# A context attention whose score tiles are handled in pairs of heads, with another order on VectorE

### What is the reference?

```python
q = query @ Wq.T + bq
k = key @ Wk.T + bk
v = value @ Wv.T + bv
q = q.reshape(B, T, NUM_HEADS, HEAD_DIM).transpose(0, 2, 1, 3)
...
scale = 1.0 / jnp.sqrt(jnp.asarray(HEAD_DIM, q.dtype))
scores = jnp.einsum('bhtd,bhsd->bhts', q, k) * scale
attn = jax.nn.softmax(scores, axis=-1)
ctx = jnp.einsum('bhts,bhsd->bhtd', attn, v)
ctx = ctx.transpose(0, 2, 1, 3).reshape(B, T, D_MODEL)
return ctx @ Wo.T + bo
```

### Which lines change?

Two heads share a score tile of two PSUM banks, and each copy, shift and exponential takes two heads (1024 elements a partition). Each maximum takes half of the columns of two heads (512 elements). The order on VectorE, which differed from step to step, becomes the same in all: the first pair's shift, the maxima (with the fold at c = 3), the heads (at c = 2), the second pair's shift. ScalarE's exponentials go one pair ahead of the last value tile and one behind it, as two and two heads did. The waits count pairs.

```diff
--- before.py
+++ after.py
@@ -1423,6 +1423,7 @@
     SCALE = 1.0 / math.sqrt(HD)
     KEYS, VALUES, SLOTS = 5, 12, 8
     HALF = CH // 2
+    PAIRS = HG // 2
     with ExitStack() as ctx:
         s = Space(nc, ctx, "context")
         w = {"k": ahead.staged_weight(0), "q": ahead.staged_weight(1), "v": ahead.w, "o": s.sb("wo", [P, DC, D])}
@@ -1449,7 +1450,7 @@
         bank = [s.ps(f"bank{n}", [P, CH]) for n in range(2)]
         spread = s.ps("spread", [P, HG, P])
         attended = s.ps("attended", [P, 2, P])
-        score = [s.ps(f"score{r}", [P, CH]) for r in range(HG)]
+        score = [s.ps(f"score{r}", [P, 2, CH]) for r in range(PAIRS)]
 
         loaded = s.sem("loaded")
         w_loaded = {"k": own.loaded["k"], "q": own.loaded["q"], "v": ahead.w_loaded, "o": s.sem("loaded_o")}
@@ -1504,20 +1505,20 @@
 
         def act_step(n):
             u, c = divmod(n, NCH)
-            exps = [("exp", *divmod(n - NCH - 1, NCH), r) for r in range(HG)] * (0 <= n - NCH - 1 < NU * NCH)
+            exps = [("exp", *divmod(n - NCH - 1, NCH), r) for r in range(PAIRS)] * (0 <= n - NCH - 1 < NU * NCH)
             minima = [(what, u - 1) for what in ("minima_out", "minima_in")] * (c == 0 and 1 <= u <= NU)
-            out = [("copy", u, c, r) for r in range(HG)] * (u < NU) + minima[:1]
+            out = [("copy", u, c, r) for r in range(PAIRS)] * (u < NU) + minima[:1]
             values = value_tiles(n)
             out += [("key", u + 1, c)] * (u + 1 < NU) + [("spread", u - 1)] * (c == 1 and 1 <= u <= NU) + values[:len(values) - 1]
-            return out + exps[:2] + values[-1:] + minima[1:] + exps[2:]
+            return out + exps[:1] + values[-1:] + minima[1:] + exps[1:]
 
         def dve_step(n):
             u, c = divmod(n, NCH)
             b, g = divmod(u, NG)
             maxima = [("max", u, c)] * (u < NU) + [("fold", u)] * (c == NCH - 1 and u < NU)
-            shifts = [("shift", *divmod(n - NCH - 1, NCH), r) for r in range(HG)] * (0 <= n - NCH - 1 < NU * NCH)
+            shifts = [("shift", *divmod(n - NCH - 1, NCH), r) for r in range(PAIRS)] * (0 <= n - NCH - 1 < NU * NCH)
             heads = [("heads", u - 2)] * (c == 2 and u >= 2)
-            out = maxima + shifts if c == NCH - 1 else shifts + heads + maxima if c == 0 or c == 2 else maxima + shifts
+            out = shifts[:1] + maxima + heads + shifts[1:]
             out += [("minima", u)] * (c == NCH - 1 and u < NU)
             out += [("join", k) for k in range(2 * n + 1, min(2 * n + 3, B))] + [("stats", 0)] * (n == 3)
             out += [("norm", b + 1)] * (g == 1 and c == 0 and b + 1 < B)
@@ -1593,7 +1594,7 @@
                         routes.gather(pool, k, b, picked[:, b % 4, k], gathered[b % 2])
                 for n in range((NU - len(TALLIED)) * NCH):
                     u, c = divmod(n, NCH)
-                    pool.wait_ge(exped, (n + 1) * HG)
+                    pool.wait_ge(exped, (n + 1) * PAIRS)
                     w_t, acc = weights_t[:, n % SLOTS], partial[:, u % 2]
                     if c == 0:
                         if u >= 2:
@@ -1611,7 +1612,8 @@
                     what, u = t[0], t[1]
                     if what == "copy":
                         n, r = u * NCH + t[2], t[3]
-                        act.wait_ge(scored_t, n * HG + r + 1)
+                        pair = slice(2 * r, 2 * r + 2)
+                        act.wait_ge(scored_t, n * PAIRS + r + 1)
                         if r == 0 and n == SLOTS - 2:
 
                             act.wait_ge(joined, B)
@@ -1619,17 +1621,18 @@
 
                             act.wait_ge(attended_chunk, n - SLOTS + 1)
                             act.wait_ge(summed, min(n - SLOTS + 1, TALLIED[0] * NCH))
-                        nc.scalar.copy(weights_t[:, n % SLOTS, r], score[r][:].rearrange("p (k q) -> p k q", q=P)).then_inc(copied, 1)
+                        nc.scalar.copy(weights_t[:, n % SLOTS, pair], score[r][:].rearrange("p r (k q) -> p r k q", q=P)).then_inc(copied, 1)
                     elif what == "spread":
                         act.wait_ge(shift_landed, 16 * (u + 1))
                         if u:
 
-                            act.wait_ge(shifted, u * NCH * HG)
+                            act.wait_ge(shifted, u * NCH * PAIRS)
                         nc.scalar.copy(spread[:], shift[:].rearrange("p q r -> p r q")).then_inc(shift_spread, 1)
                     elif what == "exp":
                         n, r = u * NCH + t[2], t[3]
-                        act.wait_ge(shifted, n * HG + r + 1)
-                        nc.scalar.activation(weights_t[:, n % SLOTS, r], weights_t[:, n % SLOTS, r], ACT.Exp).then_inc(exped, 1)
+                        pair = slice(2 * r, 2 * r + 2)
+                        act.wait_ge(shifted, n * PAIRS + r + 1)
+                        nc.scalar.activation(weights_t[:, n % SLOTS, pair], weights_t[:, n % SLOTS, pair], ACT.Exp).then_inc(exped, 1)
                     elif what == "minima_out":
                         act.wait_ge(minima_set, u + 1)
                         act.dma_start(minima_dram[u], row_min[:]).then_inc(minima_landed, 16)
@@ -1682,20 +1685,22 @@
                         if c == 0 and u:
                             dve.wait_ge(folded, u)
                         elif c:
-                            dve.wait_ge(maxed, n * HG)
-                        for r in range(HG):
-                            dve.wait_ge(copied, n * HG + r + 1)
+                            dve.wait_ge(maxed, n * PAIRS)
+                        for r in range(PAIRS):
+                            pair = slice(2 * r, 2 * r + 2)
+                            dve.wait_ge(copied, n * PAIRS + r + 1)
                             if c == 0:
-                                scores_t = weights_t[:, n % SLOTS, r].rearrange("p k q -> p (k q)")
-                                nc.vector.tensor_tensor(highest[:, r], scores_t[:, 0:HALF], score[r][:, HALF:], ALU.max).then_inc(maxed, 1)
+                                scores_t = weights_t[:, n % SLOTS, pair, 0:2].rearrange("p r k q -> p r (k q)")
+                                nc.vector.tensor_tensor(highest[:, pair], scores_t, score[r][:, :, HALF:], ALU.max).then_inc(maxed, 1)
                             else:
-                                last = nc.vector.tensor_tensor(highest[:, r], highest[:, r], score[r][:, 0:HALF], ALU.max)
+                                last = nc.vector.tensor_tensor(highest[:, pair], highest[:, pair], score[r][:, :, 0:HALF], ALU.max)
                         if c:
                             link(last)
-                            for r in range(HG):
-                                nc.vector.tensor_tensor(highest[:, r], highest[:, r], score[r][:, HALF:], ALU.max).then_inc(maxed, 1)
+                            for r in range(PAIRS):
+                                pair = slice(2 * r, 2 * r + 2)
+                                nc.vector.tensor_tensor(highest[:, pair], highest[:, pair], score[r][:, :, HALF:], ALU.max).then_inc(maxed, 1)
                     elif what == "fold":
-                        dve.wait_ge(maxed, (u + 1) * NCH * HG)
+                        dve.wait_ge(maxed, (u + 1) * NCH * PAIRS)
                         nc.vector.tensor_tensor(folded_max[:], highest[:, :, 0:P], highest[:, :, P:], ALU.max).then_inc(folded, 1)
                     elif what == "minima":
                         t = ("turned", u)
@@ -1706,11 +1711,12 @@
                     elif what == "shift":
                         c, r = t[2], t[3]
                         n = u * NCH + c
-                        dve.wait_ge(copied, n * HG + r + 1)
+                        pair = slice(2 * r, 2 * r + 2)
+                        dve.wait_ge(copied, n * PAIRS + r + 1)
                         if c == 0 and r == 0:
                             dve.wait_ge(shift_spread, u + 1)
-                        scores_t = weights_t[:, n % SLOTS, r]
-                        nc.vector.tensor_tensor(scores_t, scores_t, spread[:, r, :].unsqueeze(1).broadcast_to([P, DC, P]), ALU.add).then_inc(shifted, 1)
+                        scores_t = weights_t[:, n % SLOTS, pair]
+                        nc.vector.tensor_tensor(scores_t, scores_t, spread[:, pair].unsqueeze(2).broadcast_to([P, 2, DC, P]), ALU.add).then_inc(shifted, 1)
                     elif what == "heads":
                         b, g = divmod(u, NG)
                         dve.wait_ge(attended_chunk, (u + 1) * NCH)
@@ -1763,12 +1769,12 @@
                         for k in range(DC):
                             for r in range(HG):
                                 rows = slice(r * HD, (r + 1) * HD)
-                                if k == 0 and n:
-
-                                    pe.wait_ge(maxed, (n - 1) * HG + r + 1)
-                                last = nc.tensor.matmul(score[r][:, k * P:(k + 1) * P], keys_t[rows, n % KEYS, k * P:(k + 1) * P],
+                                if k == 0 and n and r % 2 == 0:
+
```

(6 more changed lines are left out.)

### Where does the old version spend its time?

One profiled execution on the slowest core, in us unless ns is written; L12 is line 12 of the kernel. 1 busy time (PEld: TensorE's weight loads), 2 busy tenths in 40 slices (PEclk: granted clock), 3 DMA queues, 4 the chain that ended last, 5 costly groups with the idle time before them and its releaser, 6 DMA issues. The chain is left out here.

```text
span 3744.1 us, 73944 instructions
## 1 busy us (share of the span) xinstructions
PE 3627.6 (97%) x30558; PEld 2699.8 (72%) x30558; DVE 2347.5 (63%) x4257; ACT 1547.0 (41%) x3181; POOL 1372.5 (37%) x1113
## 2 busy tenths in 40 slices
PE   8999999999999999999999999999999999999997
PEld 5878778778787887867756556666666666667785
DVE  5676757666666757645555332667767676767557
ACT  2232333332323233224433322466666666666444
POOL 3252525243333425202221120255555555563322
PEclk9999999999999999999999999999999999999999
DMA  4222222222222122320040365212112112101000
GB/s 150 71 70 60 70 71 71 68 73 61 71 54 75 40 80 60 93 74 24 24 141 24 112 243 196 66 56 69 47 50 66 56 39 72 52 21 45 26 2 24
DMA packets 156763, 259.05 MB, mean 69 GB/s; under 512 B 20944, under 2 KB 63568, under 8 KB 154640
## 3 DMA queue, kind: packets, MB, share of 16 engines
q1 hardware_dynamic: 121872, 188.15, 15.9%
q0 software_dynamic: 13104, 47.98, 3.8%
q10 hardware_dynamic: 21456, 18.20, 2.5%
HBM read 221.16 MB, written 33.13 MB: 68 GB/s over the span
## 5 line engine op out<-in xcount | busy, mean ns | idle before, releaser
L1604 POOL TENSOR_TENSOR context_partial<-context_partial,context_weights_t 128x512 f32<-128x512 f32 x300 | 381.5, 1272 | 316.1 <-ACT context_weights_t L1632 299.6
L635 PE MATMUL swishmax_bank<-ahead_stream,ahead_w 128*128 128x512 f32 x1024 | 475.7, 607 | 11.1 <-DMA ahead_stream<-in_context_t_dram 7.1
L1813 PE MATMUL context_bank<-ahead_stream,ahead_staged 128*128 128x512 f32 x1024 | 475.1, 607 | 2.2 <-PEq L1181 1.7
L467 ACT COPY swishmax_raw<-swishmax_score 128x1024 f32<-128x1024 f32 x128 | 129.5, 1012 | 616.5 <-PE swishmax_score L606 614.0
L447 POOL TENSOR_TENSOR swishmax_partial_sum<-swishmax_partial_sum,swishmax_exps 128x512 f32<-128x512 f32 x96 | 123.9, 1290 | 648.4 <-ACT swishmax_exps L473 648.1
L1713 DVE TENSOR_TENSOR context_weights_t<-context_weights_t,context_spread 128x512 f32<-128x512 f32 x512 | 315.0, 681 | 59.4 <-ACT context_spread L1628 55.8
L635 PEld LDWEIGHTS swishmax_bank<-ahead_stream,ahead_w 128*128 128x128 f32 x1024 | 184.8, 190 | 211.9 <-issue 192.1
L1813 PEld LDWEIGHTS context_bank<-ahead_stream,ahead_staged 128*128 128x128 f32 x1024 | 184.6, 190 | 203.0 <-issue 187.4
L1632 ACT ACTIVATE context_weights_t<-context_weights_t 128x512 f32<-128x512 f32 x512 | 298.8, 626 | 63.7 <-DVE context_weights_t L1713 61.8
L1622 ACT COPY context_weights_t<-context_score 128x512 f32<-128x512 f32 x512 | 262.4, 599 | 141.1 <-PE context_score L1769 140.3
L1822 PEld LDWEIGHTS context_bank<-ahead_w,ahead_stream 128*128 128x128 f32 x2304 | 275.7, 192 | 54.8 <-issue 54.2
(11 more groups left out here) (386 smaller groups left out, 6598.8 us busy)
## 6 DMA issues: line engine op xcount, KB each, us to landing
ahead_stream<-in_context_t_dram SPq DMA_DIRECT2D x78, 1024.0 KB, 6.9
swishmax_context<-in_context_dram POOLq DMA_DIRECT2D x32, 1024.0 KB, 5.8
swishmax_down<-_L_xattn_value_down_dram SPq DMA_DIRECT2D x64, 256.0 KB, 3.4
swishmax_up<-in_L_xattn_value_up_dram SPq DMA_DIRECT2D x32, 512.0 KB, 6.9
ahead_values<-ahead_staged SPq DMA_DIRECT2D x14, 1024.0 KB, 8.8
context_values<-ahead_values SPq DMA_DIRECT2D x56, 256.0 KB, 3.3
experts_w<-in_L_ffn_W_dram SPq DMA_DIRECT2D x16, 512.0 KB, 12.5
context_shift<-context_minima ACTq DMA_DIRECT2D x32, 256.0 KB, 3.5
```

The costliest lines, as they stand in the source:

```text
L635: last = nc.tensor.matmul(bank_t[:], w_key[:, k, g * P:(g + 1) * P], context_t[:, c, k, :], start=k == 0, stop=k == DC - 1)
L1604: link(nc.gpsimd.tensor_tensor(acc, acc, w_t[:, :, k, :], ALU.add))
L1813: last = nc.tensor.matmul(bank_t[:], w["k"][:, k, g * P:(g + 1) * P], context_t[:, c, k, :], start=k == 0, stop=k == DC - 1)
```

### What were the times without the change?

| | |
|---|---|
| time of the profiled execution | 3745.92 us |
| its span | 3744.1 us |
| mean granted clock of TensorE | 0.992 |
| second layer's context attention | about 2354 to 3440 us of the span |
| busy there: PE, DVE, ACT, POOL | 1065.93, 768.56, 689.82, 581.07 us of 1086 us |

### What was predicted before the run?

The prediction took TensorE to set the pace in the changed stage, stopped only by late maxima. From 3746.7 us it took 38 saved, 85 for waits and 3 for the fold added: about 3797 us, 8 times in 10 between 3773 and 3822.

### What happened to the run time?

Slower: a run takes 3.2% more time than it did.

The kernel after took 3863.49 us (median of 4 runs, 3859.79 to 3873.71) against 3742.28 us for the kernel before (a fourth run brought its median down from 3746.71): a ratio of 1.0321, 95% interval 1.0304 to 1.0338, or about 121 us. The profiled execution took 3864.25 us with a span of 3862.4 us, 118.3 us longer than before. From the start of the first score burst to that of its last instruction, the stage grew by 114.9 us, from 1074.1 to 1189.0 us (2354.0 to 3428.1, now 2352.1 to 3541.1), so nearly all of it lies there. The mean granted clock fell from 0.992 to 0.976: in this stage from 1.00 to 0.94, ahead of it 0.99 in both, behind it 0.98 and 0.96.

What follows compares the result with a forecast made beforehand.

Steps and rivals of the forecast that it cites:

- The maxima would end 10.5 us into the step: Second step of each unit: first shift waits for the spread, maxima end near 10.5 us, TensorE waits; 85 us added.
- The sum of the waits: Score bursts' waits in the changed stage: 85 us and 3 us added, 38 us saved.
- The 3 us for the later fold: Fourth step of the units: the fold comes a little later, adding another 3 us.
- TensorE's clock: TensorE in the changed stage: the forecast names no change of clock and has no term for one.
- The heads behind the maxima: Third step of most units: nearly all of about 41 us of score burst waiting behind the heads goes, 38 us saved.
- The forecast's other side: Second step: spread early enough that TensorE isn't held, only the saving left, about 3709 us; faster by over 0.5%: 0.05.
- Wider operations: ScalarE and VectorE in the changed stage: they save fixed cost, but neither bounds the stage; no size given.

### Why was the prediction right in the direction and wrong in the size?

The prediction said slower, 3797 us within 3773 to 3822; the kernel took 3863.49 us, against 3742.28 before. The main cause of the 121 us: in step c = 1 of each unit the first pair's shift stands ahead of the maxima on VectorE, and it waits for the spread, which ScalarE makes only behind the key tile. So the maxima are late and TensorE, which sets the pace, waits and then runs slow. With the maxima ahead of the shifts in c = 1 alone, all else as changed, the kernel took 3748.96 us (ratio to before 1.001); with the spread made ahead of the key tile 3741.45 us. The pairs alone took 3740.29 us and the new order alone, with single heads, 3886.69 us, so the order makes the loss and the pairs soften it.

Step by step:

- The maxima would end 10.5 us into the step and TensorE wait about 3.0 us in 30 units, 85 us in all. Right: they end at 10.40 us, and in most units the wait is 2.36 us of idle time and 0.5 us inside the burst. In all it is 69.5 us idle and, at 0.5 us in each of 31 bursts, 15.5 inside.
- The sum of the waits would be 85 + 3 - 38 = 50 us more. Right: the bursts and the idle time ahead of them grew by 67 us (192.1 to 259.2), of which 18 are the slow clock inside the bursts, which leaves 49 us. The 3 us for the later fold were less: TensorE's idle time ahead of the turned maxima went from 0.9 to 1.7 us.
- TensorE's clock was taken to stay where it was. This is the step that failed. The sum had no term for it, and took everything behind the wait at 2.4 GHz. In the profile of two such waits the granted clock is 1.00 up to the idle time and 0.57 to 0.63 in the burst behind it, and the key tile behind it takes 4.3 to 6.0 us in 25 of 30 units instead of 3.70. That costs 41 us at the key tiles (475.1 to 516.1) and 18 us in the bursts, 59 of the 71 us by which the loss exceeded the 50 forecast. That idleness is its cause was shown by putting 9 matmuls of no use into the idle time: maxima as late as ever, key tiles back at 607 ns, clock 0.991, and 3818.85 us, 45 us faster with more work. The Trainium skill, "TensorE: Matmul & The Clock Gate", Part 1, says that the clock gate halves TensorE's clock by how busy it has been of late; the trace agrees, with 1.00 before the idle time and 0.57 behind it.
- The heads behind the maxima would save 38 us. Nearly right for the bursts: with the maxima first in c = 1 the bursts and their idle time fell by 35.5 us. But it is not a gain in itself, and this too was missed: the next unit's weighted sum waits for the heads in the same step. Where TensorE isn't slowed, that wait takes most of the saving back: in the same kernel the weighted sum's idle time rose by 28.0 us. In the changed kernel itself it rose by 2.9 us only, as the slow key tile gives the heads their time.
- The forecast's other side was 3709 us, with only the saving left, if the spread came early enough. The spread made ahead of the key tile gave 3741.45 us: TensorE was idle for 17.6 us ahead of the weighted sum, 15.2 of it for the heads, and the burst behind c = 1 still took half a microsecond longer in 22 units.
- Wider operations would save fixed cost that nobody waits for. Right: two shifts of two heads take 2.34 us where four of one took 2.47, four maxima 2.56 us (twice 1.28) where eight took 2.83 (1.41 and 1.42), and the pairs alone are even with before.

The parts give 49 + 1 + 3 + 41 + 18 = 112 of the 115 us by which the stage grew. The other 3 us, and 3 more outside the stage, are not assigned.

### What carries over to other kernels?

Before an operation is put ahead of others in an engine's order, look at what it waits for at its latest: here one shift in four steps waits for a result that is made far behind, and everything behind it on VectorE inherits that wait. When such a wait reaches TensorE, price it with the clock: add to the wait what the work behind it costs at the lower clock (here 59 us on top of 85 us of waits), and compare it with the waits in the profile that left the clock alone (here 0.68 us idle). And when something is moved behind another in the same step, list everybody who waits for what was moved, not only those who waited for the other.

### What did the runs show of the hardware?

- An idle time of 2.36 us in each unit, after a step at full load, was enough to bring the granted clock to a mix of 1.2 and 2.4 GHz (0.57 to 0.63 in the burst behind it), in most units and not in all: the key tile behind it was slow in 25 of 30. In three of these the burst still took its 1.67 us and only the key tile behind it was slow, 5.4 us. What sets the other five apart is not shown. The waits of 1.57 us before, 0.68 of it with no matmul at all, left every key tile behind them at 3.70 us.
- Work of no use kept the clock up: with 9 matmuls in the idle time, every key tile behind it took 3.70 us, and the kernel was 45 us faster.
- The added matmuls of 128x128 in float32 took 4.26 us for 18 and 2.25 us for 9 (busy time of 127.7 and 67.4 us over 30 units), two instructions each (1080 and 540 instructions).
- Two shifts of 128x1024 back to back take 2.34 us where four of 128x512 took 2.47, and two copies of 128x1024 by ScalarE take 1.92 where four of 128x512 took 2.06. So half as many instructions saved 5 to 7%, where the mean durations of single ones suggest more: 11% for the shifts (1215 ns against twice 681) and 15% for the copies (1013 against twice 599). Four shifts that follow each other take less than four times 681 ns, so each starts before the last is done.
